# Half of the transposes replaced by a mix in natural layout and a gather through DRAM

**Trace summary.** The page is one execution under the profiler, slowest core; times in us unless marked ns, Lnnn a source line. Parts: engine busy times, 40 slices in busy tenths (PEclk is TensorE's granted clock), DMA queues, the critical chain, the costliest instruction groups (busy, mean ns, idle before and its releaser), DMA issues.

```text
span 160.9 us, 6823 instructions
## 1 busy us (share of the span) xinstructions
PE 152.3 (95%) x3130; PEld 94.9 (59%) x3130; DVE 83.3 (52%) x138; ACT 70.5 (44%) x79; POOL 46.8 (29%) x53
## 2 busy tenths in 40 slices
PE   6998999999999999999999999999999999999950
PEld 4664555446666666666666666666666666664320
DVE  1223345556556665555556655666555556665330
ACT  3845444444443333444444443333344444444500
POOL 3772004442443342222222221112222222222240
PEclk9999999999999999999999999999999999999996
DMA  4586229997777775121211111111111111111131
GB/s 126 150 245 231 85 100 258 391 322 226 247 248 226 239 228 213 67 69 65 73 54 38 47 65 69 69 65 69 69 69 65 69 66 46 37 61 65 65 130 65
DMA packets 7611, 20.49 MB, mean 127 GB/s; under 512 B 1184, under 2 KB 3616, under 8 KB 7584
## 3 DMA queue, kind: packets, MB, share of 16 engines
q0 software_dynamic: 4352, 16.78, 30.1%
q1 hardware_dynamic: 3088, 3.29, 7.0%
q10 hardware_dynamic: 144, 0.00, 0.1%
HBM read 11.67 MB, written 8.40 MB: 125 GB/s over the span
## 4 chain that ended last, share of the span: by engine, by line
PE 91%; ACT 2%; DVE 1%; issue 1%; POOLq 1%; POOL 1%; DVEq 0%
PE ps L459 34%; PE ps L480 32%; PE ps L435 10%; PE ps L413 9%; PE ps L340 1%; PE ps L489 1%; PE ps L393 1%; PE ps L381 1%; ACT L211 1%; POOLq L46 1%; PE ps L364 1%; ACT hid L240 1%; POOL out L189 1%; DVE g L318 0%; DVE t L299 0%
## 5 line engine op out<-in xcount | busy, mean ns | idle before, releaser
L240 ACT ACTIVATE hid<-ps 128x1024 f32<-128x1024 f32 x64 | 62.1, 1020 | 74.7 <-PE ps L459 74.7
L459 PE MATMUL ps<-t,up_w 64*64 64x512 f32 x512 | 63.4, 590 | 0.7 <-DVE t L299 0.7
L189 POOL DMA_INDIRECT out<-g,idx x32 | 30.9, 965 | 102.5 <-DVE g L312 100.1
L480 PE MATMUL ps<-hid,dn 64*64 64x512 f32 x480 | 59.4, 590 | 0.0
L312 DVE TENSOR_TENSOR g<-ps,g 128x512 f32<-128x512 f32 x60 | 41.2, 687 | 26.7 <-PE ps L480 26.7
L285 DVE COPY xp<-ps 128x512 f32<-128x512 f32 x30 | 20.8, 692 | 29.3 <-PE ps L413 29.3
L435 PEld LDWEIGHTS ps<-mix_w,xp 64*64 64x64 f32 x1024 | 25.5, 134 | 13.6 <-issue 8.4
L413 PEld LDWEIGHTS ps<-cond,g 64*64 64x64 f32 x1024 | 25.8, 137 | 12.8 <-issue 9.7
L459 PEld LDWEIGHTS ps<-t,up_w 64*64 64x64 f32 x512 | 23.7, 134 | 13.8 <-issue 13.8
L480 PEld LDWEIGHTS ps<-hid,dn 64*64 64x64 f32 x480 | 22.6, 134 | 12.6 <-issue 11.4
L299 DVE TENSOR_TENSOR t<-ps,mix_b 128x512 f32<-128x512 f32 x32 | 21.8, 682 | 6.9 <-PE ps L435 6.9
(11 more groups left out here) (42 smaller groups left out, 20.4 us busy)
## 6 DMA issues: line engine op xcount, KB each, us to landing
mix_b<-bias_dram SPq DMA_DIRECT2D x3, 256.0 KB, 4.0
up_w<-up_l SPq DMA_DIRECT2D x1, 512.0 KB
dn<-down_l SPq DMA_DIRECT2D x1, 512.0 KB, 6.7
out<-g,idx POOLq DMA_INDIRECT x32
up_w<-up_l SPq DMA_DIRECT2D x2, 128.0 KB, 4.2
dn<-down_l SPq DMA_DIRECT2D x2, 128.0 KB, 5.4
up_w<-up_l SPq DMA_DIRECT2D x1, 256.0 KB, 3.1
dn<-down_l SPq DMA_DIRECT2D x1, 256.0 KB, 4.2
```

The costliest lines, as they stand in the source:

```text
L189: pool.indirect_dma_start(out=out, out_offset=bass.IndirectOffsetOnAxis(ap=idx[:, c, q:q + 1], axis=0), in_=g[:, c, q, :], in_offset=None) ...
L240: nc.scalar.activation(hid[:, r % 2, c, :, :], ps[:, HB + 2 * c:HB + 2 * c + 2, :], ACT.Gelu).then_inc(s_gelu, 1)
L459: last = nc.tensor.matmul(ps[half(j), HB + 2 * n + e, :], up_w[half(e), c, n * P + j * DH:n * P + (j + 1) * DH], t[half(e), r % 2, :], sta ...
L480: last = nc.tensor.matmul(ps[half(e), YB + i, :], dn[half(i), c, e, n, :], hid[half(i), r % 2, n, e, :], start=(n == 0), stop=(n == MC - 1))
```

**Timings so far.**

| | before |
|---|---|
| time, median of three runs | 162.88 us (162.88 to 163.6) |
| the profiled execution, its span | 163.65 us, 160.9 us |
| TensorE (PE) busy, 3130 matmuls | 152.3 us, 95% |
| VectorE (DVE) busy | 83.3 us, 52% |
| ScalarE (ACT) busy | 70.5 us, 44% |
| GpSimd (POOL) busy | 46.8 us, 29% |
| chain that ended last | PE 91% |
| moved by DMA | 20.49 MB, mean 127 GB/s |

**Task.**

```python
h = gelu(embedding @ W0 + b0)
h = gelu(h @ W1 + b1)
att = softmax(h @ W2 + b2)
agg_w = einsum('bk,koi->boi', att, weight)         # 32 x 64 x 64
agg_b = att @ bias_k
mixed = einsum('boi,bih->boh', agg_w, x) + agg_b[:, :, None]
t = mixed.reshape(2048, 1024)[:, perm].reshape(2048, 16, 64)
t = gelu(einsum('bhd,hdm->bhm', t, up))            # m = 256
t = einsum('bhm,hmd->bhd', t, down).reshape(2048, 1024)
out = x + t[:, argsort(perm)].reshape(x.shape)
```

**Patch.** Quarters 0 and 1 (tiles 0 to 15) keep their way, with two differences: the copy to `xp` from tile 2 on is done by ScalarE behind the Gelu of the tile two before, and `trans` stands inside `down`, between its two halves. For quarters 2 and 3, x is also loaded in its natural layout (64-channel blocks of two batch rows on partitions), mixed from there without a transpose in unpermuted order (`natural`, steps 6 to 21, between up and down), given its bias by VectorE into one of four buffers, stored to DRAM by SyncE, and gathered from there in permuted order into one of six `t` buffers, which up reads. The gather is issued five tiles ahead on GpSimd; the first of a quarter waits for that quarter's eight stores. The residual x of the later quarters is still gathered into `g`, in two parts where there was one.

```diff
--- before.py
+++ after.py
@@ -13,6 +13,14 @@
 CHUNKS = D // P
 TILES = CHUNKS * QT
 HW = TW // 2
+NAT_Q = 2
+TURNED = NAT_Q * CHUNKS
+NATURAL = TILES - TURNED
+T_RING, N_RING = 6, 4
+
+def natural_in(r):
+
+    return [r - 6] if 0 <= r - 6 < NATURAL else []
 BQ = B // QT
 PAIRS = BQ // 2
 HALF = PAIRS * CH
...
@@ -141,6 +157,13 @@
 
                 lo, hi = LOADS[n]
                 sp.dma_start(dn_sb[:, lo:hi, :], dn_rows[:, lo:hi, :]).then_inc(s_dn[n], 16)
+
+            def load_x(q):
+
+                rows = xn[q * TW:(q + 1) * TW, :].rearrange("(a p) d -> p a d", p=P)
+                for h in range(2):
+                    sp.dma_start(x_nat[:, q % 2, :, h * TW:(h + 1) * TW], rows[:, :, h * TW:(h + 1) * TW]
+                                 ).then_inc(s_x_nat[q], 16)
 
             load_up(0)
             sp.wait_ge(s_gathered[0], 16)
@@ -160,6 +183,15 @@
                              ).then_inc(s_mixb[q], 16)
             load_up(3)
             load_dn(3)
+            load_x(NAT_Q)
+            for n in range(NATURAL):
+                q, m = n // CHUNKS, n % CHUNKS
+                sp.wait_ge(s_t_nat, n + 1)
+                sp.dma_start(t_dram[q][m * P:(m + 1) * P, :], t_nat[:, n % N_RING, :]).then_inc(s_t_out[m], 16)
+                if n == 0 and NAT_Q + 1 < QT:
+                    load_x(NAT_Q + 1)
+                if n == CHUNKS - 1 and NAT_Q + 2 < QT:
+                    load_x(NAT_Q + 2)
             sp.wait_ge(s_scattered, TILES * 16)
 
         @block.gpsimd
@@ -172,12 +204,30 @@
                                         in_offset=bass.IndirectOffsetOnAxis(ap=perm_sb[:, c:c + 1], axis=0),
                                         ).then_inc(s_gathered[c], 16)
 
-            def gather_rest(c):
-
-                pool.indirect_dma_start(out=g[:, c, 1:QT, :].rearrange("p q n -> p (q n)"), out_offset=None,
-                                        in_=xt_rest,
+            def gather_second(c):
+
+                pool.indirect_dma_start(out=g[:, c, 1, :], out_offset=None, in_=xt_second,
                                         in_offset=bass.IndirectOffsetOnAxis(ap=perm_sb[:, c:c + 1], axis=0),
-                                        ).then_inc(s_gathered_rest[c], 16)
+                                        ).then_inc(s_gathered_second[c], 16)
+
+            def gather_last(c):
+
+                pool.indirect_dma_start(out=g[:, c, 2:QT, :].rearrange("p q n -> p (q n)"), out_offset=None, in_=xt_last,
+                                        in_offset=bass.IndirectOffsetOnAxis(ap=perm_sb[:, c:c + 1], axis=0),
+                                        ).then_inc(s_gathered_last[c], 16)
+
+            def gather_t(r):
+
+                if not TURNED <= r < TILES:
+                    return
+                q, c = r // CHUNKS, r % CHUNKS
+                pool.wait_ge(s_upped, (r - T_RING + 1) * MC)
+                if c == 0:
+                    for m in range(CHUNKS):
+                        pool.wait_ge(s_t_out[m], 16 * (q - NAT_Q + 1))
+                pool.indirect_dma_start(out=t[:, r % T_RING, :], out_offset=None, in_=t_dram[q - NAT_Q],
+                                        in_offset=bass.IndirectOffsetOnAxis(ap=perm_sb[:, c:c + 1], axis=0),
+                                        ).then_inc(s_t_in[r % T_RING], 16)
 
             def scatter(r):
 
@@ -195,9 +245,12 @@
                 gather(c)
             pool.wait_ge(s_idx, QT)
             for r in range(TILES):
+                gather_t(r + 5)
                 scatter(r)
                 if r < CHUNKS:
-                    gather_rest(r)
+                    gather_second(r)
+                elif r < 2 * CHUNKS:
+                    gather_last(r - CHUNKS)
 
         @block.scalar
         def _(act):
@@ -232,6 +285,14 @@
                         mix_w[:, PAIRS:QT * PAIRS, bank * 32:(bank + 1) * 32].rearrange("p a (n o) -> p n a o", n=2),
                         aggregated_rest(slice(0, P), bank), ACT.Copy).then_inc(s_mixw, 1)
 
+            def take_xp(r):
+
+                if not 2 <= r < TURNED:
+                    return
+                act.wait_ge(s_trans, r + 1)
+                act.wait_ge(s_mix, r - 1)
+                nc.scalar.activation(xp[:, r % 2, :, :], ps[:, ZB:ZB + 2, 0:HALF], ACT.Copy).then_inc(s_xp, 1)
+
             for r in range(TILES):
                 for c in range(MC):
                     act.wait_ge(s_upped, r * MC + c + 1)
@@ -241,6 +302,7 @@
                                          ACT.Gelu).then_inc(s_gelu, 1)
                 if r == 0:
                     take_rest()
+                take_xp(r + 2)
 
         @block.vector
         def _(dve):
@@ -275,36 +337,51 @@
                                         cond[:, C_SEL:C_SEL + 16].rearrange("p (a o) -> p a o", a=1).broadcast_to((P, hi - lo, 16)),
                                         ALU.mult).then_inc(s_sel, 1)
 
-            def take_xp(r):
-
-                if not 0 <= r < TILES:
-                    return
-                dve.wait_ge(s_trans, r + 1)
-                if r >= 2:
-                    dve.wait_ge(s_mix, r - 1)
-                nc.vector.tensor_copy(xp[:, r % 2, :, :], ps[:, ZB:ZB + 2, 0:HALF]).then_inc(s_xp, 1)
-
             def take_t(r):
 
-                if not 0 <= r < TILES:
+                if not 0 <= r < TURNED:
                     return
                 q, c = r // CHUNKS, r % CHUNKS
                 if c == 0:
                     dve.wait_ge(s_mixb[q], 16 if q else 1)
                 dve.wait_ge(s_mix, r + 1)
-                if r >= 2:
-                    dve.wait_ge(s_upped, (r - 1) * MC)
+                if r >= T_RING:
+                    dve.wait_ge(s_upped, (r - T_RING + 1) * MC)
                 mixed = ps[:, ZB:ZB + 2, HALF:2 * HALF].rearrange("p h (a o) -> p h a o", o=CH)
-                to = t[:, r % 2, :].rearrange("p (a h o) -> p h a o", h=2, o=CH)
+                to = t[:, r % T_RING, :].rearrange("p (a h o) -> p h a o", h=2, o=CH)
                 nc.vector.tensor_tensor(to, mixed,
                                         mix_b[:, q * TW:(q + 1) * TW].rearrange("p (a h o) -> p h a o", h=2, o=CH),
                                         ALU.add).then_inc(s_t, 1)
 
+            def take_natural(n):
+
+                q, m = NAT_Q + n // CHUNKS, n % CHUNKS
+                if m == 0:
+                    dve.wait_ge(s_mixb[q], 16)
+                dve.wait_ge(s_nat, n + 1)
+                if n >= N_RING:
+                    k = n - N_RING
+                    dve.wait_ge(s_t_out[k % CHUNKS], 16 * (k // CHUNKS + 1))
+                mixed = ps[:, ZB:ZB + 2, HALF:2 * HALF].rearrange("p h (a o) -> p h a o", o=CH)
+                to = t_nat[:, n % N_RING, :].rearrange("p (a h o) -> p h a o", h=2, o=CH)
+                nc.vector.tensor_tensor(to, mixed,
+                                        mix_b[:, q * TW:(q + 1) * TW].rearrange("p (a h o) -> p h a o", h=2, o=CH),
+                                        ALU.add).then_inc(s_t_nat, 1)
+
+            def rows_landed(r):
+
+                q, c = r // CHUNKS, r % CHUNKS
+                if q == 1:
+                    dve.wait_ge(s_gathered_second[c], 16)
+                elif q == 2:
+                    dve.wait_ge(s_gathered_last[c], 16)
+
             def final(r, i):
 
                 if not 0 <= r < TILES - 2:
                     return
                 if i == 0:
+                    rows_landed(r)
                     dve.wait_ge(s_down, r + 1)
                 else:
                     dve.wait_ge(s_final, 2 * r + 1)
@@ -326,7 +403,8 @@
                 final(r - 2, 0)
                 take_t(r + 1)
                 final(r - 2, 1)
-                take_xp(r + 2)
+                for n in natural_in(r):
+                    take_natural(n)
             final_col(TILES - 2, YB, 0, TW, 1)
             final_col(TILES - 1, ZB, 0, HW, 2)
             final_col(TILES - 1, ZB + 1, HW, TW, 3)
@@ -394,19 +472,49 @@
                                             bias_terms[:, :, :].rearrange("p b o -> p (b o)"), start=True, stop=True)
                 last.then_inc(s_biased, 1)
 
+            def mixed_before(r, n):
+
+                done = [i for step in range(r) for i in natural_in(step)] + natural_in(r)[:n]
+                if done:
+                    pe.wait_ge(s_t_nat, len(done))
+
+            def natural(r, k):
+
+                if k >= len(natural_in(r)):
+                    return
+                n = natural_in(r)[k]
+                q, m = NAT_Q + n // CHUNKS, n % CHUNKS
+                pe.wait_ge(s_t, min(r + 2, TURNED))
+                pe.wait_ge(s_xp, min(r + 2 + k, TURNED))
+                if n:
+                    pe.wait_ge(s_t_nat, n)
+                if n == 0:
+                    pe.wait_ge(s_mixw, 3)
+                if m == 0:
+                    pe.wait_ge(s_x_nat[q], 32)
+                for a in range(PAIRS):
+                    pair = q * PAIRS + a
+                    for h in range(2):
```

(46 more changed lines are left out.)

**Predicted.** TensorE was taken to bound the kernel: 7.4 us saved less 4.95 given back, about 2.4 us, with about half a microsecond of DRAM waiting expected besides; forecast 160.9 us, range 157.3 to 164.5.

**Outcome.** The edit cost 1.9% of the run time.

The changed kernel takes 165.97 us (median, 165.85 to 166.45) against 162.88 us: a ratio of 1.0191, with a 95% interval of 1.0147 to 1.0234. It is slower by 3.1 us, where 2 us less had been forecast. The profiled execution's span grew from 160.9 to 164.6 us. Executions of a kernel fall into a faster and a slower group; ratios compare the faster alone, while the profiles without the load of x and with all four edits are of slower ones.

What follows compares the result with a forecast made beforehand.

Steps and rivals of the forecast that it cites:

- The saving: TensorE's chain in the steady stretch: sixteen of the 32 transposes go, 16 x 0.46 = 7.4 us off.
- the hand-over through DRAM: First gather of a quarter needs its eighth store: about half a microsecond of waiting over the two hand-overs.
- The third term: In eight steps transposes wait until VectorE has emptied the natural mix: about 1.1 us given back.
- The first term: Copy of tile 2 follows two mixed-weight copies on ScalarE, so its mix starts late: 1.25 us, once.
- The second term: Copy after the transposes has half of a down (0.86 us) to hide in: about 0.1 us late, 14 times, 1.4 us.
- The fourth term: A down waits for two VectorE passes of 0.69 us: 0.1 us in some twelve steps, 1.2 us.
- The risk named: Hand-over store and gather land late; first tiles of each gathered quarter wait 2 to 3 us; kernel takes 165 us.

Runs made afterwards that it cites:

- all four edits: Changed kernel with VectorE's natural-mix pass cut to 128 columns, x not loaded in natural layout, no DRAM round trip, tile 2's copy on VectorE: ratio 0.9682 to the kernel before.

**Why the prediction was wrong.**

The forecast was 160.9 us; 165.97 us was measured, 3.1 us slower than before. The saving had been sized rightly: 16 transposes at 0.46 us. Where only the transposes went, in steps 14 to 21, a step fell from 4.37 to 3.90 us. What was given back came to about 11 us instead of the 5.5 of the forecast's terms (4.95 and half a microsecond for the hand-over through DRAM). By the traces these 11 us are: late start of the mix of tile 2 1.3, copies with too little work in front of them 1.8, transposes late behind VectorE's pass 3.0, downs waiting for VectorE 0.6, stops of TensorE some 2.4 more than before, GpSimd's drain at the end 2.0. The stops and the drain had no term; the third was put at 1.1.

**The main cause** is that the work moved into steps 6 to 13, the eight in which mix, natural mix and transposes all run, did not fit there. Those eight steps took 44.56 us instead of 34.93, of which eight moved mixes explain 3.7. Two things made up most of the other 5.9 us. First, mix, natural mix and transposes all write PSUM banks 4 and 5 and each must be read before the next may write, and only half of a down, 0.86 us, stands between the natural mix and the transposes, while in seven of the eight steps 1.21 to 1.33 us pass from the last natural matmul's issue to the first transpose, which makes the transposes 3.0 us late in all. With VectorE's read of the natural mix cut to a quarter of its columns, the kernel came from 1.0191 to 1.0013 of the time before, 2.9 us less, and a step from about 5.4 to 5.0 us. Second, the 4 MB load of x in natural layout filled the DMA queues (share 1.02 and 0.96) and TensorE stopped inside the transposes, some 1.5 us in these steps and 0.9 us more than before in the steps ahead of them; without that load the ratio was 0.9990, 3.3 us less (2.1 us in the profiled execution). With both taken away, the copy of tile 2 back on VectorE, and no round trip, it was 0.9682: the gain of the removed transposes exists, and was lost to what these four edits take out.

**The third term, transposes waiting for VectorE's pass, was mis-sized**: "0.26 + 0.69 us, against 0.86 us of down", about 1.1 us in eight steps (the figures given make 0.09 us a step, 0.7 in eight; what the rest stood for is not said). In kind it was right; it cost 0.22 to 0.47 us a step, 3.0 us by the trace and 2.9 by the run with the shortened read. The 0.26 us was read from the modelled end of the matmuls to the start of the read, whereas the down behind them begins at their issue, 0.18 us before that end; and the signal back to TensorE, 0.14 us, was left out. The read starts 0.38 to 0.49 us after the last issue in seven of the eight steps.

**What was missed, first: stops of TensorE under a loaded queue.** No term of the sum was for them. The 4 MB of extra load was thought of as a risk to the round trip alone. Each marked stop ended 1.4 to 1.5 us after a 16 KB packet of the instruction queue had landed; that it waited for instructions is inferred from this.

**What was missed, second: the drain at the end.** GpSimd's drain grew from 5.19 to 7.15 us, with 72 indirect transfers instead of 48. That is 1.96 us on the end of the program, and the forecast had no term for it.

**The first term was right.** The copy of tile 2 behind ScalarE's two copies: forecast 1.25 us, once; the trace shows 1.28, and with the copy back on VectorE the ratio fell from 1.0191 to 1.0112, by 1.3 us.

**The second term, the copy to `xp` with only half of a down behind the transposes, was about right**: 0.1 us in 14 steps was forecast, 1.4 us; steps 1 and 2 are longer by 0.08 to 0.10 us, and steps 6 to 13, with VectorE's read of the natural mix shortened, by 0.17 us (5.00 against 4.83), some 1.8 us in all.

**The fourth term, downs waiting for two VectorE passes, was over-sized**: 1.2 us forecast; the last nine steps took 31.66 us, 0.6 us above 9 x (1.72 + 1.73), up and down alone.

**The risk named, that the first tiles of the gathered quarters wait for the hand-over through DRAM, did not happen**, neither the half microsecond nor the 2 to 3 us: steps 14 to 21 are 3.90 us each with and without the round trip, and leaving it out left the ratio at 1.0191. That the 165 us named with this risk lie near the measured time is luck.

On the PSUM turns the Trainium skill, "PSUM — Partial Sum Buffer", section "PSUM bank collisions raise a hardware error", asks that access be guarded by bank and quadrant (a group of 32 partitions), not by address, because two engines on one bank and quadrant at once raise an error. VectorE reads the natural mix from other columns of banks 4 and 5 than TensorE's transposes write, and the kernel still makes read and write take turns; no run here let them meet, so the error itself is not shown.

**What to carry to other kernels.**

When work is moved into another stage, count how often the buffers of that stage change hands in one step, and price each hand-over from issue to issue (last matmul issued, read, signal, next matmul issued), not from the modelled end of a matmul. A loaded queue can slow an engine that waits for none of the loaded data, so new traffic belongs in the sum as well as its landing times. The end of the program belongs in the sum too: GpSimd's drain was 1.96 us longer here, for a reason that stays open.

**What the runs showed of the hardware that was not expected.**

**TensorE's stops end just after an instruction packet has landed.** Each visible stop marked "issue" in the transposes ended 1.4 to 1.5 us after a 16 KB packet of the instruction queue had landed, in the trace's records of that queue (us):

```
kernel                          packet landed   stop ended   stop lasted
before                              32.89          34.32         0.28
changed                             35.90          37.39         0.60
changed                             58.37          59.81         0.93
natural pass cut to 128 columns     57.29          58.81         1.48
no round trip through DRAM          35.60          37.03         0.72
no round trip through DRAM          53.15          54.55         1.71
tile 2's copy on VectorE            34.60          35.98         0.58
tile 2's copy on VectorE            57.27          58.65         1.47
```

Kernels stop at the same places: the changed kernel, the one without the round trip and the one with tile 2's copy on VectorE all have one when 25 of a tile's 32 transposes are left, and the changed kernel, the one with the shortened read and the one with tile 2's copy on VectorE one when six are left. The stops fall at 34 to 60 us, under loaded queues; without the load of x no stop was marked, though one step of 4.95 us kept an excess of 0.5 us. The stretch of 88 to 112 us, with a share of 0.84, has none either; there fewer matmuls are issued in a microsecond (420 in 24 us against 272 in 11.6 us busy), but that this is the reason was not tested. That the packets wait behind data is inferred from these coincidences and from the run without the load; how far ahead they are asked for was not seen. The Trainium skill, "Runtime: NRT & Kernel Launch", section "Instruction fetch mechanics", says that the sequencer fetches blocks of 16 KiB over a DMA queue of its own and that crossing a block is mostly hidden. The blocks agree (21 packets, 0.34 MB); hidden they were not, up to 1.71 us in one stop.

**GpSimd's drain at the end** was 5.19 us with 48 indirect transfers, 5.84 with 56 and 7.15 with 72 (in all four kernels that have 72), which is 0.082 us for each. But 6.70 us with 56 in the run with all four edits does not fit that line, so what sets it stays open.
